# An attention and channel-mix block on eight cores: the string that interleaves the eight instruction streams is made anew

## The chip, the cores and the metric

The kernel runs on all eight cores of one Trainium2 chip. Each core takes a part of the queries and all of the keys, and no core waits for another. The time is the device time in microseconds (us) of the slowest core. On each core TensorE (PE) multiplies matrices into eight banks of PSUM, ScalarE (ACT), VectorE (DVE) and GpSimd (POOL) read and write beside it, and SyncE (SP) issues nearly all DMAs. The engines run their own instruction lists in order and meet at semaphores.

## What is computed

One transformer layer over 4096 tokens of 256 channels: layer norm, causal attention with 16 heads of 16 channels, residual; layer norm, a channel mix with a one-token shift, residual.

```python
def attn(x, wq, wk, wv, wo):                     # x: (1, 4096, 256), 16 heads
    q, k, v = x @ wq.T, x @ wk.T, x @ wv.T       # then split into heads
    scores = einsum('bhqd,bhkd->bhqk', qh, kh) / sqrt(16)
    attn = softmax(where(causal, scores, -10000.0))
    return ctx.reshape(B, S, D) @ wo.T
def ffn(x, W_r, W_k, W_v, mu_r, mu_k):
    xr = mu_r * x + (1.0 - mu_r) * x_prev
    xk = mu_k * x + (1.0 - mu_k) * x_prev
    return sigmoid(xr @ W_r.T) * (square(relu(xk @ W_k.T)) @ W_v.T)
x = x + attn(layernorm(x), wq, wk, wv, wo)
x = x + ffn(layernorm(x), W_r, W_k, W_v, mu_r, mu_k)
```

## The kernel before

The keys come in eight chunks of 512 tokens (`NT`). For each chunk VectorE takes the statistics (`stats`, L787 to L847), GpSimd makes the reciprocal deviation (`rstd`, L612) and scales the rows (`scale`, L625), TensorE turns them (`xturn`, L1025; ScalarE copies, L684), and projects them to keys (`project`, L1041) and values (`value`, L1061). A key projection comes in two halves. ScalarE copies each half to fp16 (the high part, L701), VectorE subtracts to get the low part (L855), and SyncE then places both in the tensor `keys` by six DMAs per chunk (`bands`, or one by one `band`, L472). The queries go the same way (L1020, L1030, L1041 with `wqT`). The weights wk, wq and wv are centred and scaled by VectorE (`wscale`, L826 and L829) and turned by TensorE (`wturn`, L1005) first. ScalarE writes the values of a chunk behind a memset of GpSimd (`ones`, L600). SyncE loads chunk j with `x_load` (L520), its rows of constants with `rows_load` (L528), and the weights of the second half with `late_load` (L551).

The attention runs in 16 units (R, g): four ranges of queries by four groups of heads. For each unit TensorE computes the scores against every key in steps of 512 (`max`, L1079, with the mask at L968), and VectorE reduces each to a row maximum (L873, remainders L871). At the end of a unit VectorE takes the negated maximum (`negmax`, L880), GpSimd splits it into two fp16 parts (L642 to L649), TensorE turns it (`turn_max`, L1092), ScalarE copies it and SyncE writes it into the queries (`m_load`, L562 and L564), so that the score matmuls that follow have the maximum subtracted. Then come the scores proper (`score`, L985), ScalarE's exponential (L730), and the sums of values (`pv`, L1150). When a range is done, `ctx_turn` (L1166; L888 and L890 on VectorE), `back`, `attn` (L1198, L900), the second layer norm, `mix`, `up`, `gate` and `down` finish its tokens.

`make_streams` writes these steps as eight lists: l (loads), k (keys), q (queries), v (values), m (maxima), s (scores), p (sums of values), f (the finishing steps). The string `ORDER`, 1015 letters, interleaves them: each letter takes the next step of its stream. `make_plan` gives the plan, and every engine walks the plan and issues its own part of each step. So one string sets the order on all five engines. It also sets which of the seven banks a step gets: in `attention_mix`, `take_banks` gives the bank that was taken longest ago, and TensorE waits until its last reader has released it.

Of the kernel before, what the change touches and what calls it, by code (L numbers as in the profile page):

```python
# [136 lines left out]
def make_streams():  # L137
# [51 lines left out]


ORDER = (
    "lkkkqlklklqlkqllkkkvkqlvkqkkklkvlllkkkvkqvkqkkqvkkkqqkkkkqvvvvklqqlkqkkvvlkkvklkklkvklmmmvvvvvmmmkkv",
    "mkmmkvmmmmkmmkmmkmmkkvmkkvmkmvmmmmkmmmmmkfkkkkkmmmlmmmmmmmmkkvmmssmmmmvvkmfmvmmsssmmmsssspkpmssmmmmp",
    "mpsssvssvmmmmkssmmppmskslmmppssmmkvsssmkssmppmmssssvmmmmkssspmpmssmmssmppmssmmmvssmmvmpssmpkmmmsspmm",
    "mssssfpmfmfsmsmmpssmmsspmsmsfpmmmmfkssssmmppfmmmssvmfffksspmmmkmmsmsfmmssfmssssmmpmmvmmssmfssmpmmmvs",
    "fmspssmmmmmmpfsspfmmmmssssmmppmssmsmmfsmfmmssmmpsmssfmspsmsmmvfsssmsmmpffpmpmmmfssffmmssmssmmfpsmsss",
    "mmpvfmmsskmsspmsmsfmmvmssssmmpmmmmssmppmssmfmmkvfmmmspsmmssmsmksmssmpmsmsmmpssssmlmpmssmssmmpmmsmmms",
    "pmmssmfvsspmmmspsmmssfsmskmmpmmssmpssmssmkmfmffmsmspsmsmmpssssmmpmssmmsspmmsmspmfmssmmmpmmsssspmmmmf",
    "mmssmsspmmssfssmmsmspssmmsfsmssmpmsmsmmppssmmvssmmmpmmmssmpssfssmmssmpmmmsssspmmmmssmmsspmmssmsspmsm",
    "smssmssmpmmssmsspmfmspsmmmsspmmssmsspmmssmssmpmfmssmmpmmsssspmmmsmsmmpssmmmpssmmssssmmmsspmmmspsmssp",  # L200
    "mmsmsfssmmssmpmmmssmfsspssmmmsspssmsmmmsfpmfffpssssffssssssmpppssssfpsssspsspssfsspsssssspsssspfsspf",
    "fpfpfffffffffff",
)

# [1112 lines left out]
```

## Time and profile before

| | us |
|---|---|
| median of 3 runs | 325.06 |
| lowest and highest run | 323.99, 325.91 |
| the profiled execution | 324.79 |
| its span on the slowest core | 323.1 |
| TensorE, VectorE, ScalarE, GpSimd busy in that span | 303.8, 244.3, 217.4, 63.1 |

A TensorE that shows busy is not at its peak, since the ends of its matmuls are modelled. The timelines give for every run of like instructions its start, its duration from first start to last end, how many there are, and in brackets the time that the engine had been idle and what ended it. The rows by stretch give the stretch, its length, the busy time and the number of instructions of PE, of PE's weight loads, of DVE, ACT and POOL, the granted clock of TensorE as a share of 2.4 GHz, the share of the DMA engines' time, and GB/s. Instructions of VectorE and ScalarE overlap a little, so the pace is read from start to start.

### The profile page before, as it was taken

The numbers are of one execution on the slowest core, as the hardware profiler recorded it, in microseconds if no ns is written. First come the engines' busy times: TensorE is split into PE (matmuls) and PEld (weight loads), VectorE is DVE, ScalarE is ACT, GpSimd is POOL, SyncE is SP. The second block draws the span as 40 slices with busy tenths as digits, with TensorE's granted clock in tenths as the row PEclk, the third lists the DMA queues.
The fourth block names the chain that finished last, engine by engine and source line by source line (L and its number), as shares of the span: only waits on it lengthen the run. The fifth ranks groups of instructions, "written<-read, shape, count | busy, mean of one in ns | idle before, by whom it ended". The sixth has DMA issues, their size and how long they took to land.

```text
span 323.1 us, 15259 instructions; the slowest of 8 cores (320.7 to 323.1 us)
## 1 busy us (share of the span) xinstructions
PE 303.8 (94%) x6796; PEld 212.7 (66%) x6796; DVE 244.3 (76%) x538; ACT 217.4 (67%) x317; POOL 63.1 (20%) x195
## 2 busy tenths in 40 slices
PE   8799997889999999999999999899999999999985
PEld 8545664555677676766666767667776676678763
DVE  3965444899868779798988989998998998971032
ACT  1334443333587886786778687888979988899932
POOL 5296312343121211102020101110101102020010
PEclk9759999999999999999999999999999999999999
DMA  6956999975723000000000110000000000000000
GB/s 161 297 136 97 142 146 144 184 133 162 113 53 90 6 4 4 4 18 21 19 4 6 36 35 26 21 18 6 21 4 4 20 4 4 2 4 10 17 2 17
DMA packets 10642, 17.76 MB, mean 55 GB/s; under 512 B 2202, under 2 KB 5226, under 8 KB 10554
## 3 DMA queue, kind: packets, MB, share of 16 engines
q1 hardware_dynamic: 10272, 16.63, 25.6%
q8 instruction: 54, 0.88, 1.2%
q0 software_dynamic: 160, 0.08, 0.2%
q14 instruction: 12, 0.10, 0.1%
q10 hardware_dynamic: 144, 0.07, 0.1%
HBM read 9.02 MB, written 0.53 MB: 30 GB/s over the span
## 4 chain that ended last, share of the span: by engine, by line
PE 59%; DVE 19%; ACT 7%; DMA 6%; issue 6%; SPq 2%; POOL 1%; POOLq 0%; DVEq 0%; ACTq 0%
PE ctx_ps L1150 16%; DVE row_max L873 12%; PE banks L1079 10%; PE banks L985 9%; PE banks L1041 8%; ACT probs L730 6%; PE banks L1061 5%; DMA values<-core_x 4%; PE banks L1198 3%; DVE bn L787 2%; DMA early<-core_wq 2%; PE banks L1217 2%; PE banks L1025 1%; SPq L472 1%; PE banks L1092 1%
## 5 line engine op out<-in xcount | busy, mean ns | idle before, releaser
L873 DVE TENSOR_REDUCE row_max<-banks 128x1 f32<-128x512 f32 x288 | 177.8, 681 | 19.3 <-PE banks L1079 12.7
L730 ACT ACTIVATE probs<-banks,pow_out 128x1008 f32<-128x1008 f32 (+3 forms) x164 | 162.2, 1040 | 26.6 <-PE banks L985 25.6
L1150 PE MATMUL ctx_ps<-probs,values 128*32 128x126 f32 (+1 forms) x2656 | 81.7, 264 | 0.5 <-POOL probs L660 0.4
L1079 PE MATMUL banks<-keys,queries 59*64 59x512 f16 (+3 forms) x704 | 77.9, 356 | 3.3 <-issue 2.1
L985 PE MATMUL banks<-queries,keys 59*64 59x126 f16 (+1 forms) x2656 | 69.5, 215 | 2.8 <-ACT probs L730 1.2
L1150 PEld LDWEIGHTS ctx_ps<-probs,values 128*32 128x32 f32 x2656 | 62.8, 109 | 13.4 <-issue 8.8
L985 PEld LDWEIGHTS banks<-queries,keys 59*64 59x64 f16 x2656 | 51.1, 106 | 21.8 <-issue 6.4
L660 POOL TENSOR_SCALAR_AFFINE_SELECT probs<-probs 62x126 f32<-62x126 f32 x64 | 18.7, 293 | 123.8 <-ACT probs L730 123.6
L1079 PEld LDWEIGHTS banks<-keys,queries 59*64 59x64 f16 x704 | 26.7, 105 | 23.5 <-issue 8.7
L1041 PE MATMUL banks<-shared,wkT 128*128 128x512 f32 x64 | 33.4, 660 | 1.5 <-DVE row_max L873 0.8
L1061 PE MATMUL banks<-wvT,shared 128*128 128x256 f32 x128 | 33.4, 392 | 0.0
L701 ACT CAST halves<-banks 128x512 f16<-128x512 f32 x16 | 9.4, 586 | 28.7 <-PE banks L1041 28.6
L1061 PEld LDWEIGHTS banks<-wvT,shared 128*128 128x128 f32 x128 | 22.5, 189 | 6.8 <-issue 3.5
L695 ACT COPY values<-banks 128x256 f32<-128x256 f32 x32 | 12.0, 374 | 16.4 <-PE banks L1061 12.6
L1041 PEld LDWEIGHTS banks<-shared,wkT 128*128 128x128 f32 x64 | 12.4, 207 | 14.1 <-issue 12.4
L855 DVE TENSOR_TENSOR halves<-banks,halves 128x512 f16<-128x512 f32 x16 | 11.0, 689 | 12.9 <-ACT halves L701 12.9
L642 POOL TENSOR_SCALAR neg_max<-neg_max 128x4 f32<-128x4 f32 (+1 forms) x16 | 3.3, 203 | 59.2 <-DVE neg_max L880 59.2
L612 POOL TENSOR_TENSOR rstd<-var_eps,half_minus 128x4 f32<-128x4 f32 (+1 forms) x10 | 9.7, 969 | 22.6 <-DVE var_eps L847 22.6
L625 POOL TENSOR_SCALAR values<-values,rstd 128x256 f32<-128x256 f32 x28 | 13.1, 484 | 0.5
L787 DVE BATCH_NORM_STATS2 bn<-values 128x6 f32<-128x256 f32 x32 | 11.2, 409 | 2.5 <-DMA values<-core_x 2.5
L968 PE MATMUL banks<-eye_big,tri 62*64 62x62 f16 (+1 forms) x144 | 12.0, 188 | 0.0
L888 DVE RECIPROCAL recip<-banks 126x16 f32<-126x16 f32 (+3 forms) x7 | 1.6, 224 | 12.4 <-PE banks L1166 12.2
(120 smaller groups left out, 233.3 us busy)
## 6 DMA issues: line engine op xcount, KB each, us to landing
keys<-halves SPq DMA_DIRECT2D x48, 128.0 KB, 4.5
values<-core_x SPq DMA_DIRECT2D x8, 512.0 KB, 12.9
keys<-core_key_rows SPq DMA_DIRECT2D x16, 88.0 KB
shared<-core_xqp SPq DMA_DIRECT2D x1, 640.0 KB, 9.7
queries<-ctx_sb SPq DMA_DIRECT2D x4, 144.0 KB, 6.5
queries<-max_turned SPq DMA_DIRECT2D x32, 1.0 KB
shared<-core_xq SPq DMA_DIRECT2D x4, 126.0 KB
out<-shared SPq DMA_DIRECT2D x4, 126.0 KB
```

Source lines behind the costliest of these rows:

```text
L625: last = nc.gpsimd.tensor_scalar(src[0:p], src[0:p], rstd[0:p, i:i + 1], 1.0, ALU.mult, ALU.mult)
L660: nc.gpsimd.affine_select(own, own, [[0, 2], [1, RC]], ALU.is_ge, 0.0, base=-1, channel_multiplier=-1)\
L695: nc.scalar.copy(dst, bank[:, 0:D].rearrange("p (h d) -> p h d", d=DK)).then_inc(v_ready, 1)
L730: nc.scalar.activation(probs[:, s % PSLOTS, :, 0:w], banks[:, low:low + 2, 0:w], ACT.Exp, scale=pow_out[:, 5:6]).then_inc(probs_ready, 1)
L787: last = nc.vector.bn_stats(bn[0:p, i], src)
L873: nc.vector.reduce_max(row_max[:, slot, e, n, c:c + 1], bank, AXX).then_inc(max_done, 1)
L968: return nc.tensor.matmul(dst, left, right, start=False, stop=True, tile_position=tile_position)
L985: last = nc.tensor.matmul(banks[head_rows(half, 64), bank_of[score] + e, at:at + TQ - first], keys_of(g, h, e, P * kb + 64 * half, 64), by ...
L1041: last = nc.tensor.matmul(bank, wT[name][:, c, P * oc:P * (oc + 1)], xqT[:, c, 0:QM] if which == "q" else xT[:, which, c], start=(c == 0), ...
L1061: last = nc.tensor.matmul(bank[:, 0:D], xT[:, j, c, P * k:P * (k + 1)], wT["wv"][:, c], start=(c == 0), stop=(c == NC - 1))
L1079: last = nc.tensor.matmul(bank[head_rows(x, 64), at:at + w], queries_of(g, x, e, slice(RS * r, RS * (r + 1))), keys_of(g, x, e, T * c, w), ...
L1150: last = nc.tensor.matmul(ctx_ps[32 * i:32 * i + 32, first:TQ], values[:, v0:v0 + 32], probs[:, slots[x], e, at:at + TQ - first], start=(k ...
```

## The change

The string `ORDER` is replaced by another one with the same count of every letter; it was made with durations of the placements as measured. No other line changes, no instruction is added or taken away, and within one stream the order of the steps stays. The first of the eleven rows, in the old and in the new form:

```diff
@@ -189,16 +189,16 @@

 ORDER = (
-    "lkkkqlklklqlkqllkkkvkqlvkqkkklkvlllkkkvkqvkqkkqvkkkqqkkkkqvvvvklqqlkqkkvvlkkvklkklkvklmmmvvvvvmmmkkv",
...
+    "kklkqlklqllklqklllkkkkqqvvklkklkkqlkkqvkkkkqkvqqlvkvkqvvkkvqlkqvkvqkvkvkkkkvvvkkkklvkkvlmmmmmlvlkkvk",
...
```

**Place 1, the first key projection.** TensorE, from the turn of the weight wk on: L1005 turns a weight (four transposes), L1025 a chunk, L1041 is the key projection (two matmuls a half), L1061 a value block. Before:

```order
3 L1005 MATMUL banks<-eye,early 128x128 x4
4 L1025 MATMUL banks<-eye,values 128x128 x8
5 L1041 MATMUL banks<-shared,wkT 128x512 x2
6 L1005 MATMUL banks<-eye,early 128x128 x4
7 L1041 MATMUL banks<-shared,wkT 128x512 x2
8 L1025 MATMUL banks<-eye,values 128x128 x8
9 L1061 MATMUL banks<-wvT,shared 128x256 x2
10 L1005 MATMUL banks<-eye,early 128x128 x4
11 L1020 MATMUL banks<-eye,shared 128x128 x4
12 L1061 MATMUL banks<-wvT,shared 128x256 x2
13 L1041 MATMUL banks<-shared,wkT 128x512 x4
```

and now:

```order
3 L1005 MATMUL banks<-eye,early 128x128 x4
4 L1025 MATMUL banks<-eye,values 128x128 x8
5 L1041 MATMUL banks<-shared,wkT 128x512 x4
6 L1005 MATMUL banks<-eye,early 128x128 x8
7 L1025 MATMUL banks<-eye,values 128x128 x8
8 L1020 MATMUL banks<-eye,shared 128x128 x8
9 L1030 MATMUL banks<-eye,shared 128x64 x2
10 L1061 MATMUL banks<-wvT,shared 128x256 x2
11 L1041 MATMUL banks<-shared,wkT 128x512 x2
12 L1061 MATMUL banks<-wvT,shared 128x256 x2
13 L1041 MATMUL banks<-shared,wkT 128x512 x2
```

The two halves of the first key projection stand together now, ahead of the turns of the other two weights (which are turned one behind the other, wq first), and all turns of chunk 1 and of the queries stand ahead of the first value block. At the same place GpSimd, whose L612 is an `rstd`, L625 a `scale` and L600 the memset for the first values, before:

```order
27 L612 TENSOR_TENSOR rstd<-var_eps,half_minus 128x4
28 L625 TENSOR_SCALAR values<-values,rstd 128x256 x4
29 L600 MEMSET values 128x64
30 L612 TENSOR_TENSOR rstd<-var_eps,half_minus 128x4
31 L625 TENSOR_SCALAR values<-values,rstd 128x256 x4
```

and now:

```order
27 L612 TENSOR_TENSOR rstd<-var_eps,half_minus 128x4
28 L625 TENSOR_SCALAR values<-values,rstd 128x256 x4
29 L612 TENSOR_TENSOR rstd<-var_eps,half_minus 128x4
30 L625 TENSOR_SCALAR values<-values,rstd 128x256 x4
31 L600 MEMSET values 128x64 x2
```

The memset moved behind the rstd and the scale of chunk 3, and now stands directly ahead of the next chunk's.

**Place 2, the first maxima.** TensorE; `x8` at L1061 are four value blocks, L1079 with L968 the maxima of the first unit. Before:

```order
25 L1041 MATMUL banks<-shared,wkT 128x512 x4
26 L1079 MATMUL banks<-keys,queries 64x512 x2
27 L968 MATMUL banks<-eye_big,tri 64x62 x2
28 L1079 MATMUL banks<-keys,queries 64x512 x2
29 L968 MATMUL banks<-eye_big,tri 64x62 x2
30 L1079 MATMUL banks<-keys,queries 64x512 x2
31 L1061 MATMUL banks<-wvT,shared 128x256 x8
32 L1079 MATMUL banks<-keys,queries 64x512 x4
33 L968 MATMUL banks<-eye_big,tri 64x62 x2
34 L1079 MATMUL banks<-keys,queries 64x512 x2
35 L968 MATMUL banks<-eye_big,tri 64x62 x2
36 L1025 MATMUL banks<-eye,values 128x128 x4
```

and now:

```order
22 L1025 MATMUL banks<-eye,values 128x128 x4
23 L1061 MATMUL banks<-wvT,shared 128x256 x4
24 L1025 MATMUL banks<-eye,values 128x128 x4
25 L1061 MATMUL banks<-wvT,shared 128x256 x2
26 L1041 MATMUL banks<-shared,wkT 128x512 x4
27 L1061 MATMUL banks<-wvT,shared 128x256 x2
28 L1079 MATMUL banks<-keys,queries 64x512 x2
29 L968 MATMUL banks<-eye_big,tri 64x62 x2
30 L1079 MATMUL banks<-keys,queries 64x512 x2
31 L968 MATMUL banks<-eye_big,tri 64x62 x2
32 L1079 MATMUL banks<-keys,queries 64x512 x6
33 L968 MATMUL banks<-eye_big,tri 64x62 x2
```

The four value blocks of chunk 2, which stood between the third and the fourth maximum, are now spread over the rows ahead of the first one.

**Place 3, the end of unit (3, 1).** VectorE, one piece of the difference; L880 ends the unit, L888 and L890 belong to the `ctx_turn` of range 2:

```order
-L873 TENSOR_REDUCE row_max<-banks 128x1 x20
+L873 TENSOR_REDUCE row_max<-banks 128x1 x19
+L871 TENSOR_REDUCE row_max<-banks 128x1 x2
+L880 TENSOR_REDUCE neg_max<-row_max 128x2x2
 L888 RECIPROCAL recip<-banks 126x16
 L890 TENSOR_TENSOR early<-banks,recip 126x256
-L873 TENSOR_REDUCE row_max<-banks 128x1 x3
-L871 TENSOR_REDUCE row_max<-banks 128x1 x2
-L880 TENSOR_REDUCE neg_max<-row_max 128x2x2
 L873 TENSOR_REDUCE row_max<-banks 128x1 x30
```

The pair L888 and L890 moved from three maxima ahead of the unit's end to directly behind it. At the end of unit (1, 2) such a pair moved the other way. Ahead of the turn of the maxima TensorE's work changed at six ends of units: at (2, 1) from `up`, a score, `gate` and `down` to `gate` and `down`.

On SyncE the first two key placements now have the rows of chunk 2 between them, so that chunk 5's load stands directly behind the second; the late weights moved from behind the placement of chunk 4 to behind the first `m_load` of range 1, and the single placements of chunks 6 and 7 moved up, those of chunk 7 by 40 to 71 entries of the string but for the first, which moved back by 14. Chunk 6's statistics on VectorE moved behind the first two maxima of unit (0, 1).

## Rows read from the trace of the kernel before

**Rows 1.** Spans and mean granted clock of the cores:

```profile
core 0: 322.6 us, clock 0.995
...
core 2: 320.7 us, clock 0.993
...
core 5: 323.1 us, clock 0.984
```

**Rows 2.** Busy time by stretch, core 0; then clock, DMA share, GB/s:

```profile
50.00:84.00 34.00, 29.91 (x248) 18.12 (x252) 27.37 (x61) 11.33 (x26) 9.67 (x33) 1.00 0.91 160
...
120.00:288.00 168.00, 164.14 (x4612) 115.56 (x4606) 154.09 (x297) 135.29 (x171) 18.33 (x70) 1.00 0.05 14
288.00:323.00 35.00, 28.93 (x726) 22.58 (x718) 7.03 (x23) 22.86 (x38) 2.94 (x10) 1.00 0.04 11
```

**Rows 3.** Timeline of TensorE, core 0 (start, duration, instruction, idle before):

```profile
13.81 1.98 PE L1041 MATMUL banks<-shared,wkT 128*128 128x512 f32 x4 [0.78 <-ACT shared L684]
19.11 0.63 PE L1005 MATMUL banks<-eye,early 128*128 128x128 f32 x4 [3.31 <-DVE early L829]
19.57 2.91 PE L1041 MATMUL banks<-shared,wkT 128*128 128x512 f32 x4
22.27 1.74 PE L1025 MATMUL banks<-eye,values 128*128 128x128 f32 x8
```

**Rows 4.** Busy time by stretch, core 0, with the granted clock:

```profile
20.00:24.00 4.00, 4.00 (x13) 2.49 (x12) 2.28 (x9) 1.53 (x3) 3.90 (x8) 0.57 0.31 115
```

**Rows 5.** Timeline of VectorE, core 0:

```profile
20.80 0.68 DVE L855 TENSOR_TENSOR halves<-banks,halves 128x512 f16<-128x512 f32 x1
...
23.74 0.40 DVE L826 TENSOR_SCALAR q_factor<-pow_out 128x2 f32<-128x2 f32 x1
24.17 0.73 DVE L829 TENSOR_SCALAR early<-early,wq_mean_var,q_factor 128x256 f32<-128x256 f32 x2
```

**Rows 6.** Timeline of GpSimd, core 0:

```profile
26.98 0.21 POOL L600 MEMSET values<- 128x64 f32 x1
...
28.42 1.85 POOL L625 TENSOR_SCALAR values<-values,rstd 128x256 f32<-128x256 f32 x4
```

**Rows 7.** Timeline of ScalarE, core 0:

```profile
27.29 0.37 ACT L695 COPY values<-banks 128x256 f32<-128x256 f32 x1 [2.65 <-POOL values L600]
```

**Rows 8.** Timeline of TensorE around the first maxima, core 0:

```profile
50.98 0.42 PE L1079 MATMUL banks<-keys,queries 59*64 59x512 f16 x4 [1.50 <-issue]
...
51.56 3.72 PE L1061 MATMUL banks<-wvT,shared 128*128 128x256 f32 x16
...
60.42 0.33 PE L1092 MATMUL banks<-eye_h,max_parts 128*4 128x128 f16 x3 [0.87 <-POOL max_parts L649]
```

**Rows 9.** Timeline of VectorE around the first maxima, core 0:

```profile
55.66 1.89 DVE L873 TENSOR_REDUCE row_max<-banks 128x1 f32<-128x512 f32 x3 [2.32 <-PE banks L968]
...
59.13 0.18 DVE L880 TENSOR_REDUCE neg_max<-row_max 128x6 f32<-128x24 f32 x1
61.35 1.41 DVE L787 BATCH_NORM_STATS2 bn<-values 128x6 f32<-128x256 f32 x4 [2.04 <-DMA values<-core_x]
...
63.28 3.67 DVE L873 TENSOR_REDUCE row_max<-banks 128x1 f32<-128x512 f32 x6
```

**Rows 10.** Timeline of VectorE, core 2:

```profile
59.15 1.41 DVE L787 BATCH_NORM_STATS2 bn<-values 128x6 f32<-128x256 f32 x4 [0.65 <-DMA values<-core_x]
```

**Rows 11.** Timeline of VectorE at three ends of units, core 5:

```profile
120.47 1.29 DVE L873 TENSOR_REDUCE row_max<-banks 128x1 f32<-128x512 f32 x2 [1.27 <-PE banks L1079]
...
170.34 0.41 DVE L940 SCALAR_TENSOR_TENSOR shared<-shared,banks 17x256 f32<-17x256 f32 x1 [1.46 <-PE banks L1198]
...
247.32 1.29 DVE L873 TENSOR_REDUCE row_max<-banks 128x1 f32<-128x512 f32 x2 [1.45 <-PE banks L1079]
```

**Rows 12.** Timeline of SyncE's DMA issues, core 0:

```profile
74.48 0.41 SPq L551 DMA_DIRECT2D late<-core_wo  x1
...
78.25 3.82 SPq L472 DMA_DIRECT2D keys<-halves  x6
```

More of the change, by code:

```diff
@@ L191 @@
 ORDER = (
-    "lkkkqlklklqlkqllkkkvkqlvkqkkklkvlllkkkvkqvkqkkqvkkkqqkkkkqvvvvklqqlkqkkvvlkkvklkklkvklmmmvvvvvmmmkkv",
[L193 to L201, printed above, removed]
+    "kklkqlklqllklqklllkkkkqqvvklkklkkqlkkqvkkkkqkvqqlvkvkqvvkkvqlkqvkvqkvkvkkkkvvvkkkklvkkvlmmmmmlvlkkvk",
+    "vmvmmmmmmmkkmmmlmvmkkmkvkkmkkvmkmkmmmmmmmmmkkkkkmmmlmmmmmmmmkkvmmmmssmkvmkmssmmvsmmmssmsspmmssmvpppm",
+    "mkmssvsmkmfssmmssmppmsmsmmpssmmvspmssmmssppkssmmmmpmsspsvmmssmsmsppssmmmsskpmspsmmmfkmssmpssmmmfvkmm",
+    "mssfpmssmfmmsmspssmmssfmfmfpssmmpmkssmmpmmssmmpvfffmsskvmmsmmmssspmmfmmssmmfkssmmpsspmmfssmmvssmmmps",
+    "smmmpmssmmfvmssfmmmsmsmmpfmsmspmfssmmmfmsmpspsskmmssfpsmsssmmpmfssmvffmsspfkmmmpssmmffmssmmmkfssmpms",
+    "msmmpmssfsmsmssmpmmvssmmpssmmvfmsmsmmmpmmmssffsspmmmmpmsmsvssmmssmmmpssssmmpmmssmmsspkkmsmmsmsspmssm",
+    "mmssssmmppmfmmmssmvmpsmmmsmpslsssmmfpmssmsmsmffpfssmssmmpmssmmsspmmssmsspmpmssmmfmmssmsspmmssfmmssmm",
+    "mssmpmmssmmpssmmsspmsmsfssmssmmpssmmsmsppmsmfsmmvssmmpssmmssmpmmssmmmpssssmpmfmmmmssmmpssmmsspmssmfm",
+    "ssssmmpmssmmssmppsmsmmsspmmmssssmpmmssmmsspmmssmssmpmmmsssspmmmssmfmmpsmmmspssmmssmssmpmspsmssmfmssm",
+    "mssmpmssmmsspfssmmmsspmmsmsssmpmsmmmmfssspfmpffssssffssssspsssppssmssfpsssspssssppsssssffsspssspssfp",
     "fpfpfffffffffff",
```

## The prediction

> **What bounds the kernel now.** I read the spans of all cores first [rows 1], then the busy time of each engine by stage [rows 2], then each engine's own timeline around the places where the new string moves steps. The profiled execution took 324.79 us against a median of 325.06 us of the three runs, and its slowest core spans 323.1 us, so some 1.7 us lie around the span; I take them as unchanged and add every difference to 324.79.
>
> The stages in [rows 2] say who sets the pace. From 50 to 84 us VectorE is busy 27.37 of 34 us, with its losses in the first 14 us; from 120 to 288 us VectorE is busy 154.09 of 168 us and TensorE shows 164.14, so both are nearly full; from 288 us VectorE is done with its maxima and TensorE and ScalarE finish the scores. In the long middle the chain is VectorE's: one row maximum every 0.61 us (six in 3.67 us) [rows 9], 288 of them beside the remainders, and a hole at the end of each unit. So whatever is lost or won before 84 us should stay to the end. The cores show it: chunk 6's statistics begin at 61.35 us on core 0 [rows 9] and at 59.15 us on core 2 [rows 10], 2.2 us apart, and the spans are 322.6 and 320.7 us, 1.9 us apart [rows 1]. I work the front out on core 0, one of the late ones.
>
> **The front, part by part.** All instructions stay, so nothing is saved but waiting.
>
> (a) The second half of the first key projection is moved ahead of the turns of the weights wq and wv. In the kernel before TensorE waits 3.31 us for VectorE's scaled wv, turns it from 19.11 us, and only then runs that half from 19.57 to 22.48 us [rows 3]. In the new order the half follows the first at 15.8 us and ends at 15.8 + 1.98 = 17.8 us. But then the turn of wq waits for VectorE: the low half ends at 21.4 us (the next instruction may start 0.61 us after 20.80), and wq's factor and its two scalings, 0.43 us (24.17 less 23.74) and 0.73 us, stand right behind it [rows 5]. They end at 22.6 us. TensorE then idles from 17.8 to 22.6 us, 4.8 us in one piece instead of 3.31 us.
>
> (b) From 22.6 us TensorE has the same work ahead as it had at 22.27 us, and wv's turn in addition, 19.57 - 19.11 = 0.46 us [rows 3]. So it is 0.4 + 0.5 = 0.9 us behind, and gets back 0.7 us where the eight transposes at 22.27 us took 1.74 us at a clock that was still partly halved (1.04 us is my estimate at the full clock, 0.13 us each). Behind by 0.2 us, if the clock is full.
>
> (c) The clock. On core 0 the granted clock averages 0.57 from 20 to 24 us [rows 4], so it stood at 1.2 GHz for 3.4 us, in which TensorE worked throughout, after the long wait; the projection half took 2.91 us, its sister at 2.4 GHz 1.98 us [rows 3]. With 4.8 us of idleness I expect the same fall, now over the turns of the weights, of chunk 1 and of the queries: 3.4 us at half rate do the work of 1.7 us. Cost 1.7 us; from below 0, if the clock is full again by 22.6 us; from above 2.4 us, if it is half for the whole 4.8 us of work behind an idleness of that length. I take 1.7 us, the fall the row shows.
>
> The Trainium skill, "TensorE: Matmul & The Clock Gate", section "HAM oscillation — how this bites in real kernels", says that a wait inside a matmul stream re-throttles the clock and that each burst behind such a wait then starts cold. The trace agrees [rows 3, 4]. By that rule alone the burst behind the longer wait starts cold too, and the sum is as in (c); without it the front would gain.
>
> (d) The values memset. On GpSimd the memset that lets ScalarE write the first value block moved behind the next rstd and scale: it ran at 26.98 us, and the scale ahead of it now ends at 28.42 + 1.85 = 30.3 us [rows 6]. ScalarE already waited for it, until 27.29 us [rows 7], and would now wait some 3.3 us longer, with seven steps of TensorE behind it before the banks are full: some 8 us of matmuls from about 27 us, so no bank runs out. Key projection 1 gets its high copy no earlier than 31.7 us. Cost 0 on TensorE.
>
> (e) The four value blocks between the first maxima now stand ahead of them. In the kernel before TensorE idled 1.50 us until the placements had landed (50.98 us), then ran the first maxima and four value blocks in 3.72 us, and VectorE waited 2.32 us for its fourth maximum, at 55.66 us [rows 8, 9]. Now TensorE reaches the first maximum at 50.98 - 1.50 + 0.2 + 3.5 + 1.7 = 54.9 us, all placements landed. Behind it stand five maxima, two turns and three value blocks mixed with the rest, 0.6 + 0.9 + 2.6 + 0.8 = 4.9 us; VectorE ends the unit's last reduction 0.9 us after that, 60.7 us. GpSimd's parts and the turn of the maxima cost 1.1 us (60.42 less 59.31) [rows 8, 9] and the first maximum of the next unit 0.7 us more: 62.5 us.
>
> (f) Chunk 6's statistics are moved behind the first two maxima of that unit, and so no longer wait for the transfer (2.04 us of idleness, until 61.35 us [rows 9]). 62.5 + 2 x 0.61 = 63.7 us, and the statistics' 1.9 us: 65.6 us. The kernel before had the same three things done at 63.28 + 1.22 = 64.5 us. **The front costs 1.1 us** (bounds: -0.6 without the fall of the clock, +1.8 with 2.4 us of it).
>
> (g) SyncE. The seven late loads, 3.8 us of issuing from 74.48 us, stood ahead of the placement of chunk 5 at 78.25 us [rows 12]; they now stand some 20 us later. No row shows anyone waiting for chunk 5's placement, and the weights are first used behind the end of unit (1,2), at 120 us [rows 11], so 0 either way. Chunk 7's placements move up past 40 to 70 entries of the string, ahead of nothing that SyncE would then be late for. 0.
>
> **The middle.** Sixteen units end with: last reduction, GpSimd's parts, turn, first maximum of the next unit. The bare hole is about 1.45 us, as ahead of 247.32 us [rows 11]. A hole is filled if other VectorE work stands in it, and widened if TensorE arrives late at the turn. By the new string:
> - end of unit (3,1), at 247.32 us: the context's reciprocal and product stand in the hole, 0.2 + 0.4 us: -0.6.
> - end of (1,2), at 120.47 us (1.27 us of idleness behind that same pair [rows 11]): the pair left it: +0.6.
> - end of (2,1), at 170.34 us: 1.46 us of idleness ahead of the down product and 0.8 us of work, against 1.45 us in all. TensorE came to the turn through up, score, gate, down (3.3 us); up and score now stand earlier: -0.5.
> - end of (1,0): a value sum and a score less ahead of the turn: -0.4. Of (1,3) and (2,0): -0.2 each. Of (2,2): one value block out, two scores and a value sum in: +0.4.
>
> Sum -0.9 us. Bounds: 0, if TensorE, which is as full as VectorE [rows 2], only shifts its waits; -1.8, twice the sum, if small holes go too. I take -0.9. Tail: the same steps in nearly the same order, 0.
>
> **Sum:** 324.79 + 1.1 - 0.9 = 325.0; against the median 325.06 + 0.2 = 325.3, and I say 325.2 us.
>
> **Rivals.**
> 1. *The clock does not fall again* (or is full at 22.6 us). For: the idle time begins earlier, so the fall may pass within it. Against: the three cores of [rows 1] all show a mean granted clock under 1, and the wait grows. Then the front gives -0.6 us, the middle -0.9 to -1.8: 322.7 to 323.6 us, 323.2 us.
> 2. *Slower: the half clock covers the whole run from the turns of the weights to the first projection of chunk 1, and TensorE is the bound in the middle.* Place: core time 22.6 to 28 us. Price: 2.4 us of the clock, front +1.8, middle 0: 326.9 us. It decides from the point where the middle's gain falls under 0.2 us or the half stretch passes 4 us.
> 3. *Chunk 6 still sets the pace.* Its load stands behind all placements of chunk 2, and these wait for a projection that comes 1.7 us later. If it lands after 63.7 us (2.3 us later than now), each us is paid: 326 us or so at 1 us. For: the DMA engines are full there. Against: chunk 2's key rows left the queue ahead of chunk 5's load.
> 4. *The string does nothing*: the order on the chip differs but the same engine sets every stage: 325.1 us. It falls within the forecast's range.
>
> **How the numbers follow.** Forecast with rival 4: 0.45. Rival 1: 0.27. Rivals 2 and 3 together: 0.28. A measurement of this kernel can tell some 0.5% (1.6 us) from no change, so "same" is 323.4 to 326.7 us. Rival 1 lies just beyond the lower bound in most of its range, rivals 2 and 3 around the upper one; a fifth of either falls inside, and about as much of the forecast falls outside. Faster 0.28, same 0.44, slower 0.28. The range reaches to 322.3 (rival 1 with the larger middle) and 327.8 us (rival 2 with a us of rival 3). The likeliest case alone: 323.9 to 326.4 us.
>
> **What would show each step.** (a) TensorE idle for 4 to 5 us ahead of the second L1005 on core 0; (c) PEclk near 0.5 in the 3.4 us behind it, and x transposes of 1.7 us for eight; (e) no L873 wait of 2.3 us at 55 us, a first maximum at 54 to 55 us; (f) no VectorE wait on the DMA of values at 61 us; middle: 1.45 us holes at the ends of (1,0) and (2,1), and 166.5 instead of 167.3 us between the first maximum of (1,3) and the last reduction. Wrong if the first maximum comes at 53 us, or if the stretch from 120 to 288 us changes by more than 2 us.

## The result, and the profile after

| | before | after |
|---|---|---|
| median | 325.45 us of 4 runs | 347.67 us of 4 runs |
| lowest and highest | 323.99, 325.91 | 345.17, 348.2 |
| profiled execution, its longest span | 324.79, 323.1 | 347.49, 345.8 |

The kernel is slower by a ratio of 1.070 (95% interval 1.064 to 1.076). The forecast was 325.2 us with a range to 327.8 us, so it missed by far. Every execution of the kernel after had two to eight cores with the lowered clock described below, so its median stands for that.

Spans and mean granted clocks of the profiled execution, for [rows 1]:

```profile
core 0: 324.6 us, clock 0.983
core 1: 329.6 us, clock 0.978
core 2: 328.4 us, clock 0.983
core 3: 324.7 us, clock 0.979
core 4: 345.8 us, clock 0.894
core 5: 343.6 us, clock 0.895
```

There are two differences: cores 4 to 7 are 20 to 25 us longer than before at a mean clock of 0.89 to 0.90, and cores 0 to 3 are 2 to 8 us longer, with almost the full clock. Busy time by stretch of core 5 (columns as in [rows 2]):

```profile
32.00:60.00 28.00, 27.50 (x109) 17.82 (x109) 10.46 (x30) 10.03 (x22) 6.07 (x12) 0.81 0.90 146
75.00:190.00 115.00, 113.65 (x2334) 76.31 (x2332) 89.85 (x181) 73.42 (x116) 19.39 (x75) 0.81 0.19 41
195.00:288.00 93.00, 90.96 (x2722) 64.96 (x2718) 85.35 (x160) 78.11 (x93) 9.38 (x38) 1.00 0.04 11
```

and of core 0 in the same execution, for [rows 2]:

```profile
32.00:60.00 28.00, 26.20 (x142) 17.48 (x140) 13.48 (x35) 11.45 (x26) 6.34 (x13) 1.00 1.01 152
60.00:67.00 7.00, 5.75 (x39) 2.88 (x39) 4.68 (x15) 0.84 (x2) 2.09 (x7) 0.76 0.94 143
75.00:190.00 115.00, 112.11 (x2768) 77.31 (x2767) 99.48 (x197) 83.49 (x128) 18.32 (x76) 1.00 0.17 39
120.00:288.00 168.00, 164.60 (x4667) 115.31 (x4665) 154.09 (x299) 136.72 (x175) 18.85 (x73) 1.00 0.05 14
```

In 75 to 190 us TensorE looks equally full on both cores, 113.65 and 112.11 us, but core 5 gets through 2334 matmuls and core 0 through 2768. On core 5 the granted clock is 0.81, which is neither 2.4 nor 1.2 GHz. It fell to that at 31.8 us, while TensorE had worked without a pause since 22.3 us, and came back to 1.00 at 194.7 us, while TensorE was still full; in between it stood at one half for 6.8 us from 67 us. From 195 us on the cores keep the same pace.

The Trainium skill, "TensorE: Matmul & The Clock Gate", Part 1, section "Seeing it yourself", describes a limit on peak current that takes a whole die to 13/16 (0.8125, 1.95 GHz) when a third core of it starts dense matmuls, and holds while the load lasts. The size of the level agrees with the rows, 0.81. That it takes a whole die and lasts as long as the load is not what the runs below show.

The front on core 0, TensorE (start, duration, instruction, idle before), for [rows 3, 8]:

```profile
14.84 6.28 PE L1041 MATMUL banks<-shared,wkT 128*128 128x512 f32 x8 [0.68 <-ACT shared L684]
22.58 1.07 PE L1005 MATMUL banks<-eye,early 128*128 128x128 f32 x8 [1.46 <-DVE early L829]
...
53.48 0.42 PE L1079 MATMUL banks<-keys,queries 59*64 59x512 f16 x4
...
61.25 0.48 PE L1092 MATMUL banks<-eye_h,max_parts 128*4 128x128 f16 x3 [2.37 <-POOL max_parts L649]
...
63.19 1.73 PE L1061 MATMUL banks<-wvT,shared 128*128 128x256 f32 x4
```

VectorE, for [rows 9]:

```profile
59.96 0.18 DVE L880 TENSOR_REDUCE neg_max<-row_max 128x6 f32<-128x24 f32 x1
62.39 1.29 DVE L873 TENSOR_REDUCE row_max<-banks 128x1 f32<-128x512 f32 x2 [2.25 <-PE banks L968]
63.59 1.40 DVE L787 BATCH_NORM_STATS2 bn<-values 128x6 f32<-128x256 f32 x4
...
65.51 2.48 DVE L873 TENSOR_REDUCE row_max<-banks 128x1 f32<-128x512 f32 x4
```

ScalarE, for [rows 7]:

```profile
30.21 0.37 ACT L695 COPY values<-banks 128x256 f32<-128x256 f32 x1 [3.76 <-POOL values L600]
```

On this core the front ended where the forecast had it: the turns of the weights start at 22.58 us (22.6 forecast), the next unit at 62.39 (62.5), and the statistics are done by 65.5 (65.6). The first maximum in between did not: it came at 53.48 us (54.9). Two things were not in the forecast. TensorE waits 2.37 us for the parts of the maxima, where it had waited 0.87 us [rows 8], and from 61.0 us the clock is at one half for 3.4 us (0.76 in the stretch from 60 to 67 us; four matmuls of L1061 take 1.73 us). And other cores are later: VectorE's first maximum on core 1 came at 50.58 us before and at 56.71 us after.

### The profile page after: what moved, and what is told of

It reads as the page before. It is cut to its first block, busy times and chain, and to the rows that moved or that the text cites. A ratio compares the mean times of both kernels' runs of the same rounds, so it can differ in the third digit from the quotient of the medians.

```text
span 345.8 us, 15263 instructions; the slowest of 8 cores (324.6 to 345.8 us)
## 1 busy us (share of the span) xinstructions
PE 326.2 (94%) x6796; PEld 227.0 (66%) x6796; DVE 246.3 (71%) x538; ACT 218.9 (63%) x317; POOL 63.3 (18%) x195
## 4 chain that ended last, share of the span: by engine, by line
PE 71%; DVE 13%; ACT 6%; issue 4%; DMA 4%; POOL 1%; SPq 1%; POOLq 0%; ACTq 0%; DVEq 0%
PE ctx_ps L1150 18%; PE banks L1079 12%; PE banks L1041 10%; PE banks L985 10%; PE banks L1061 9%; DVE row_max L873 9%; ACT probs L730 4%; DMA values<-core_x 4%; PE banks L1198 3%; PE banks L1025 2%; PE banks L1217 2%; PE banks L1092 1%; DVE bn L787 1%; PE banks L968 1%; DVE shared L929 1%
## 5 line engine op out<-in xcount | busy, mean ns | idle before, releaser
L1150 PE MATMUL ctx_ps<-probs,values 128*32 128x126 f32 (+1 forms) x2656 | 86.6, 273 | 0.4 <-issue 0.3
L1079 PE MATMUL banks<-keys,queries 59*64 59x512 f16 (+3 forms) x704 | 81.1, 380 | 1.3 <-DVE shared L929 0.3
L985 PE MATMUL banks<-queries,keys 59*64 59x126 f16 (+1 forms) x2656 | 74.0, 220 | 1.4 <-DVE row_max L873 0.7
L1150 PEld LDWEIGHTS ctx_ps<-probs,values 128*32 128x32 f32 x2656 | 66.1, 113 | 13.9 <-issue 10.4
L985 PEld LDWEIGHTS banks<-queries,keys 59*64 59x64 f16 x2656 | 54.1, 109 | 20.5 <-DVE row_max L873 5.8
L1079 PEld LDWEIGHTS banks<-keys,queries 59*64 59x64 f16 x704 | 27.1, 110 | 21.5 <-issue 7.0
L1061 PE MATMUL banks<-wvT,shared 128*128 128x256 f32 x128 | 39.6, 446 | 0.0
L1041 PE MATMUL banks<-shared,wkT 128*128 128x512 f32 x64 | 35.7, 701 | 1.8 <-ACT shared L684 1.2
L1061 PEld LDWEIGHTS banks<-wvT,shared 128*128 128x128 f32 x128 | 26.0, 218 | 8.9 <-issue 5.4
L1041 PEld LDWEIGHTS banks<-shared,wkT 128*128 128x128 f32 x64 | 13.3, 219 | 15.9 <-issue 12.9
L625 POOL TENSOR_SCALAR values<-values,rstd 128x256 f32<-128x256 f32 x28 | 13.0, 485 | 0.7
L612 POOL TENSOR_TENSOR rstd<-var_eps,half_minus 128x4 f32<-128x4 f32 (+1 forms) x10 | 9.7, 971 | 14.7 <-DVE var_eps L847 14.7
L1025 PEld LDWEIGHTS banks<-eye,values 128*128 128x128 f32 x64 | 9.2, 163 | 4.3 <-issue 3.2
L968 PE MATMUL banks<-eye_big,tri 62*64 62x62 f16 (+1 forms) x144 | 11.8, 199 | 0.0
```

The costliest lines, as they stand in the source:

```text
L625: last = nc.gpsimd.tensor_scalar(src[0:p], src[0:p], rstd[0:p, i:i + 1], 1.0, ALU.mult, ALU.mult)
L968: return nc.tensor.matmul(dst, left, right, start=False, stop=True, tile_position=tile_position)
L985: last = nc.tensor.matmul(banks[head_rows(half, 64), bank_of[score] + e, at:at + TQ - first], keys_of(g, h, e, P * kb + 64 * half, 64), by ...
L1025: last = nc.tensor.transpose(bank[:, P * k:P * (k + 1)], x_in[:, which, k, P * c:P * (c + 1)], eye[:])
L1041: last = nc.tensor.matmul(bank, wT[name][:, c, P * oc:P * (oc + 1)], xqT[:, c, 0:QM] if which == "q" else xT[:, which, c], start=(c == 0), ...
L1061: last = nc.tensor.matmul(bank[:, 0:D], xT[:, j, c, P * k:P * (k + 1)], wT["wv"][:, c], start=(c == 0), stop=(c == NC - 1))
```

## The experiments

The question was which part of the string brings the stretches at 0.81, and what makes up the rest. In the diffs `old` and `new` are the plans that the two strings give; `+ old[:88], then new` means the first 88 steps old and all the others in the new order. The runs were made on four chips, called A to D here, each beside the kernel before; for the kernel after the record names no chip. "Long" counts executions in which at least two cores had a mean clock under 0.92; they took 337 us or more. The ratio is that of the executions that were not long, except for the kernel after and e13, which had none; where the cell is empty the record has no ratio.

| kernel | chip | time in us, median | ratio to before | long |
|---|---|---|---|---|
| before | A, B, C, D | 325.25 and 324.33, 325.05, 324.66, 325.16 | | 0 of 26, 2 of 26, 0 of 13, 0 of 21 |
| after | | 347.67 | 1.070 | 5 of 5 |
| e1_old_front | A | 330.78 | 1.020 | 0 of 4 |
| e2_new_start | A | 343.59 | | 4 of 5 |
| e3_half_moved | A | 323.59 | 0.996 (0.994 to 0.998) | 0 of 10 |
| e4_values_moved | A | 324.90 | 1.000 | 1 of 10 |
| e5_wv_first | B | 325.44 | 1.002 | 0 of 10 |
| e6_wq_first | B | 326.86 | 1.006 | 0 of 5 |
| e7_old_to_165 | B | 325.31 | 1.001 | 0 of 10 |
| e8_stats_moved | B | 326.14 | 1.004 (1.002 to 1.006) | 0 of 10 |
| e9_new_start_again | A | 344.73 | | 5 of 6 |
| e10_after_wv_first | A | 337.27 | 1.015 without the long ones | 2 of 4 |
| e11_old_start | A | 329.12 | 1.012 (1.008 to 1.017) | 0 of 4 |
| e12_half_new_tail | A | 332.00 | 1.023 (1.020 to 1.026) | 0 of 4 |
| e13_new_start_third | C | 344.19 | 1.057 | 6 of 6 |
| e14_wv_first_again | C | 341.76 | 0.997 without the long ones | 8 of 11 |
| e15_wq_first_again | C | 343.65 | | 6 of 6 |
| e16_one_swap | C | 329.96 | 1.015 (1.010 to 1.020) | 0 of 4 |
| e17_half_tail_165 | D | 324.23 | 0.997 (0.994 to 0.999) | 1 of 11 |
| e18_half_tail_512 | D | 324.21 | 0.996 (0.994 to 0.998) | 2 of 11 |

### Where in the string

```diff
e1   + old[:88], then new
e2   + new[:53], then old
e3   + project 0,1 directly behind project 0,0
e4   + value 2,0 to 2,3 ahead of the first max
```

> Steps 0 to 87 of the plan in the old order (up to the third maximum of the first unit), all the others in the new order. Theory A, that the order of the front makes the cores of a die work at a granted clock of 0.81 from 32 to 195 us: no core shows a 0.81 stretch, spans 320 to 323 us, time 323 to 325 us. Theory B, that the new order behind the first maxima does it: cores of a die with 0.81 and some 344 us, time 345 to 348 us.

> Steps 0 to 52 in the new order (up to the second half of key projection 1), all others in the old order. Theory A1, that the start alone does it (the long wait to 22.3 us on all cores, and then turns, value blocks and projections without a pause): 0.81 from about 32 us on at least two cores in each run, 345 to 348 us. Theory A2, that it takes the four value blocks ahead of the first maxima: 325 to 327 us and no core at 0.81.

> The old string with one step moved: the second half of the first key projection directly behind the first half, ahead of the turn of wv. TensorE then waits for wv from 17.8 to about 19 us and no longer. Theory A1 in the form that the moved half does it: 345 us. If the 4.8 us of waiting of the new order are needed, or the denser stretch behind them: 324 to 326 us.

> The old string with the four value blocks of chunk 2 ahead of the first maximum. Theory A2: 0.81 on some cores, 345 to 348 us. Otherwise the price of step (e) of the prediction alone: the first maxima start at about 53.2 us in place of 51, nobody waits 2.3 us for the fourth, and the time is 325 us, plus or minus 1 us.

The first 53 steps of the new string are enough for the long executions: 343.59 us, 4 of 5. The one that was not long took 323.95 us, so the new start without the stretch costs nothing. With the old front there is no long execution, but the time is 330.78 us, 5.5 us over the kernel before; neither theory had that. The moved half alone gains 0.4%. The moved value blocks alone cost nothing (0.997 to 1.003), and one of ten executions was long.

### Which part of the start, and which part of the rest

```diff
e5   + new[:53], then old; wturn wq behind wturn wv and xturn 1,0 and 1,1
e6   + e3, and wscale wq ahead of project 0,1, wturn wq ahead of wturn wv
e7   + old[:166], then new
e8   + stats 6 behind the first two max of unit (0,1)
```

> As the run with steps 0 to 52 in the new order, but wv and chunk 1 are turned ahead of wq, so that TensorE's long wait, which ends on all cores within 1 us of 22 us (1.5 to 5.2 us long in the kernel after), is broken up. Theory B1, that the common long wait followed by a common start brings the 0.81 stretch: it is gone, 323 to 325 us. Theory B2, that it is the unbroken run of turns, values and projections behind it (in the run with the new start TensorE has no pause over 0.15 us from 22.5 to 57 us on any core): 0.81 on some cores in most executions, 343 us.

> The old order with the half of the first key projection moved ahead and wq turned ahead of wv, scaled as in the new order: the long wait of the new start, with the old order of value blocks, turns and projections behind it. Theory B1: 0.81 on some cores in most executions, 343 us. Theory B2 in the form that the order behind matters: 324 to 325 us, no core at 0.81.

> Steps 0 to 165 in the old order (all of range 0's maxima), the rest new. The run with steps 0 to 87 old and the rest new took 330.8 us. If its 5.5 us are lost between the third maximum and the end of range 0 (chunk 6's statistics and two value blocks moved out of the hole at the end of the first unit), this one takes 325 us or less: range 1 gives back up to 1.5 us of loss, the stretch from the first maximum of (1,3) to the last reduction is 1 to 1.5 us shorter than 167.3 us. If the loss is in range 1 and behind, 328 to 330 us.

> The old order with one thing moved: chunk 6's statistics behind the first two maxima of unit (0,1). Step (f) of the prediction, made on core 0, would have this a gain of up to 0.8 us (the 2.04 us of waiting for the transfer go, 1.22 us of maxima stand ahead instead). Against it: on the cores whose load lands early (core 1 waits 0.88 us) the statistics lay in the hole at the end of the unit and are now paid in full, +0.6 to +1.3 us there. So: the late cores the same, the early ones 1 us later, time 325 to 326 us.

On this chip neither e5 nor e6 had a long execution, while two of 26 of the kernel before were long. The profiles showed what chip A's had not: short stretches at 0.81 even in kernels with the old front, as in e7, core 0 and then core 4:

```profile
36.00:42.00 6.00, 6.00 (x19) 3.26 (x19) 0.97 (x2) 1.50 (x4) 0.69 (x2) 0.82 1.04 158
...
36.00:42.00 6.00, 6.00 (x25) 3.86 (x24) 2.27 (x4) 2.40 (x5) 0.00 (x0) 1.00 1.06 158
```

They lasted 4 to 6 us on cores 0 to 3 in e7. So e5 and e6 could not be set against e2, which had run on another chip. Without a long stretch e6 still costs 0.6%. The statistics alone (e8) cost 0.4%, 1.1 us, which speaks against step (f) and is close to the 325 to 326 us expected. The new order behind range 0 (e7) comes out even.

```diff
e9   + e2 again, beside the next three
e10  + new; wturn wq behind wturn wv and xturn 1,0 and 1,1
e11  + old[:55], then new
e12  + e3's order up to the first max of (1,3), then new
```

> The kernel with steps 0 to 52 in the new order once more, beside the next three on one chip, since chips may differ in this. Theory B (the order of the start brings long stretches at a granted clock of 0.81): 343 us in most executions here too. If it now takes 324 to 326 us, the chip decides as well, and the comparison with the run that turned wv first, made on another chip, says nothing by itself.

> The kernel after with one step moved: the turn of wq behind the turns of wv and chunk 1. Theory B1, that TensorE's long wait which ends on all cores at nearly the same time brings the long 0.81 stretches: none over 16 us is left, 328 to 331 us (the spans of the cores that stayed at full clock in the kernel after were 324.6 to 329.6 us, and 1.7 us lie around them). Theory B2, that the unbroken run behind it does it: 345 us.

> Steps 0 to 54 of the plan old, all others new, so that the front's second part is new too (value blocks of chunk 2 ahead of the first maxima). Theory B: no long 0.81 stretch, 327 to 331 us, as with the whole front old (330.8 us). If the middle of the front alone can bring it: 345 us.

> The best of both: the old order with the half of the first key projection moved ahead (323.6 us), and the new order from the first maximum of unit (1,3) on, where the new order took 165.8 us to the last reduction against 167.3 us. 323.6 less 1.5 is 322.1 us. If the gain of the new tail goes into waits elsewhere: 323.6 us.

On chip A the new start is long in 9 of 11 executions. Exchanging two turns in the kernel after (e10) leaves two executions of four without a long stretch, at 328.88 and 330.22 us. With the old start ahead (e11) none of four is long, at 329.12 us. So the new order costs 4 to 6 us without the long stretches. e12 took 10 us more than expected and opened a question of its own, below.

Most of this is seen in e11. Busy time by stretch on cores 0, 2 and 3, on which VectorE starts the first maximum within 0.2 us (52.77, 52.91 and 52.84 us):

```profile
58.00:72.00 14.00, 11.14 (x93) 6.14 (x94) 10.96 (x33) 3.83 (x8) 5.11 (x17) 0.88 0.70 120
...
58.00:72.00 14.00, 11.07 (x63) 5.93 (x63) 10.03 (x27) 3.36 (x7) 4.83 (x16) 0.76 0.60 103
...
58.00:72.00 14.00, 10.24 (x102) 5.79 (x103) 11.99 (x35) 3.83 (x8) 5.99 (x18) 1.00 0.72 133
```

and TensorE there, core 2 and then core 3:

```profile
60.20 0.48 PE L1092 MATMUL banks<-eye_h,max_parts 128*4 128x128 f16 x3 [2.37 <-POOL max_parts L649]
62.15 2.07 PE L1061 MATMUL banks<-wvT,shared 128*128 128x256 f32 x4
64.62 2.70 PE L1041 MATMUL banks<-shared,wkT 128*128 128x512 f32 x4
...
60.12 0.33 PE L1092 MATMUL banks<-eye_h,max_parts 128*4 128x128 f16 x3 [2.36 <-POOL max_parts L649]
61.23 1.13 PE L1061 MATMUL banks<-wvT,shared 128*128 128x256 f32 x4
62.58 1.99 PE L1041 MATMUL banks<-shared,wkT 128*128 128x512 f32 x4
```

The new order leaves nothing for TensorE between the end of unit (0,0) and its turn, so it waits 2.4 us on all eight cores; before, a value block stood there and the wait was 0.87 us [rows 8]. Within or just behind the 2.4 us the clock fell to one half on seven of the eight cores of e11, for 3.4 to 6.8 us, and not on core 3. From the first maximum to the start of range 1 core 3 takes 31.0 us, core 0 32.1, core 2 33.2, and core 4, with a second half stretch from 76 us, 35.3. So the halved clock goes with 1 to 4 us here, and the slowest core sets the time: core 4's span is 328.6 us against 322.8 of core 3. In e8, where only the statistics were moved, the wait stayed at 0.87 us and no core shows a half stretch there. The value block alone was not moved, so that its absence brings the fall is read from the traces and not shown by a run of its own.

### The wait or the order behind it, on one chip

```diff
e13  + e2 again
e14  + e5 again
e15  + e6 again
e16
-value 5,3
 half 1,0,1,0
+value 5,3
```

> The kernel with steps 0 to 52 in the new order, as the control of the next two on the same chip. In two runs on one chip it had long stretches at 0.81 in 9 of 11 executions (343 to 345 us, once 359 us). The same here if it is the order; 324 to 326 us with stretches of 5 us at most if it is that chip.

> The new start with wv and chunk 1 turned ahead of wq, beside the new start itself on one chip. Theory B1 (a long common wait, then a common start without a pause): long stretches in fewer executions than the control, 324 to 326 us. Theory B2 (the order behind the wait): as many as the control.

> The old order with the long wait of the new start (4.7 us on most cores), beside the new start on one chip. Theory B1: long stretches at 0.81 in most executions, 343 us. Theory B2, that the dense order behind the wait is needed as well: 325 to 327 us.

On chip C all three have long executions: 6 of 6, 8 of 11, 6 of 6, and the kernel before has none of 13. The dense order of turns and value blocks behind the wait is not needed, since e15 has the old one. TensorE's long wait is not needed either: e14 has it broken up (on core 0 of its profiled execution into pieces of at most 1.3 us, where the kernel before waits 3.31 us in one [rows 3]) and is still long in 8 of 11. The share of core pairs that fall is 11 of 44 in e14, against 12 of 24 in e13 and 9 of 24 in e15; so few executions do not show that breaking up the wait lowers it. Neither theory is the whole of it. What e14 and e15 share with the new start and not with e3 (0 of 10, on chip A) is that wq is scaled ahead of the low part of the second half. That was not tried alone, and e3 was not run on chip C. The cause is narrowed to the start, and within it stays open.

Busy time by stretch in e13, core 0 and then core 2:

```profile
32.00:60.00 28.00, 28.00 (x109) 17.59 (x108) 11.62 (x31) 9.70 (x23) 5.96 (x12) 0.81 0.94 143
60.00:190.00 130.00, 128.55 (x2524) 85.80 (x2522) 101.19 (x208) 79.29 (x128) 23.84 (x89) 0.81 0.22 46
195.00:288.00 93.00, 89.61 (x2676) 64.28 (x2680) 85.07 (x158) 77.08 (x93) 9.80 (x38) 1.00 0.06 17
...
32.00:60.00 28.00, 27.13 (x156) 17.42 (x155) 15.04 (x45) 11.19 (x25) 7.09 (x19) 1.00 1.04 155
60.00:190.00 130.00, 127.37 (x2994) 87.13 (x2992) 114.10 (x228) 91.88 (x141) 24.50 (x90) 1.00 0.22 48
```

Cores 0 and 1 have it, 2 and 3 of the same die do not (spans 340.4, 339.9 against 319.8, 321.4 us). It starts at about 31.5 us and lasts 161.2 us on both. Over all executions it came on pairs, (0,1), (2,3), (4,5) or (6,7), never on one core of a pair. In this execution the price is 340.4 - 319.8 = 20.6 us: 161 us at 0.81 do the work of 131, and two thirds of the missing 30 us reach the end.

### The banks

> Not the front, but the banks: the kernel before with two neighbouring steps of the string exchanged, the last value block of chunk 5 and the first half of a score pair. Theory P: a score takes two neighbouring banks of seven, all other steps one, always those that were taken longest ago, so one exchange shifts which banks all later scores get. By the table of banks, of 164 pairs 48 had one of their banks taken again within four takes in the kernel before, 28 in the kernel after, 74 in the run with the new tail that took 332 us, and 74 here: 329 to 332 us. If the order alone counts and not the banks: 325 us, no change.

The exchange of two neighbouring steps costs 329.96 - 324.66 = 5.3 us. A score takes two neighbouring banks and all other steps one, so one exchange decides which banks all later scores get. From the rule in `take_banks` I counted, of the 164 pairs of banks for scores, those of which a bank had been taken within the last four takes: 48 in the kernel before, 28 in the kernel after and in e7 and e17, 39 in e18, 74 in e12 and e16. With 74 TensorE more often runs into banks that ScalarE and VectorE still read. The scores of range 3 on core 0, 200 to 285 us, in the kernel before (idle time of TensorE ahead of L985, us and times, by what ended it):

```profile
  DVE row_max L873: 4.3, 12
  ACT probs L730: 2.7, 8
```

in e16, whose order is the same from the exchange at step 279 on:

```profile
  DVE row_max L873: 7.0, 16
  ACT probs L730: 6.5, 16
```

So TensorE waits 6.5 us more in this stretch, far behind the exchange, and VectorE takes 89.1 us from the end of unit (2,3) to its last reduction, against 85.8. In e12:

```profile
  ACT probs L730: 8.8, 18
  DVE row_max L873: 8.4, 20
```

and in e17, whose order in this stretch is that of e12:

```profile
  DVE row_max L873: 2.2, 8
  ACT probs L730: 1.8, 6
```

From the first maximum of (3,0) to the last reduction e12 takes 90.0 us and e17 84.1; before it was 84.2. The count is a rough guide: 28 is no faster than 48 (e7, 1.001), and with the same 74 e12 lost more than e16.

```diff
e17  + e3's order up to step 164, then new
e18  + e3's order up to step 511, then new
```

> The half of the first key projection moved ahead, old order to the end of range 0's maxima, new order from there. With the old half in its place the same string took 325.3 us (ratio 1.001), so the moved half's 0.4% should give 324.0 us. 28 of 164 pairs get a bank back within four takes. If the gain of the moved half does not carry: 325.3 us.

> The half moved ahead, old order to unit (2,2), and new order from step 512 on, a place chosen by the table of banks: 39 of 164 pairs get a bank back within four takes (48 in the kernel before, 74 where the new order was taken up at step 312 and the time was 332 us). If the banks explain those 8 us, this one loses nothing against the moved half alone and keeps what the new order gains late: 322.5 to 323.6 us. If it is the joint itself that costs, 328 us or more.

Both take 0.3 to 0.4% less than the kernel before, as the moved half alone does. The place where the two orders meet costs nothing at step 512, and cost 8.4 us against e3 at step 312. Together with e16, which has no such place and still lost 5.3 us, this says that it was the banks. What the new order gains late does not show on top of the moved half: 324.2 against 325.2 us on chip D is e3's gain over again. Of the versions here e3 is the one to keep, with one step of the string moved.

## Why the prediction was wrong, point by point

- **(a), (b)** Half right. TensorE resumed at 22.58 us, as worked out, but had idled for 1.46 us and not 4.8 on core 0: the clock was at one half from 13.2 to 20.0 us, and the projections ended at 21.1 us. Cores 2, 4 and 6 did idle for 4.4 to 5.2 us.
- **(c) is the step that failed.** It priced a return of the half clock at 1.7 us, with bounds of 0 and 2.4. On core 0 the half clock lay over the projections and was hidden by the wait; on core 2 it stood from 20.0 to 26.8 us, and TensorE had started again at 21.84 us:

```profile
20.00:26.00 6.00, 4.16 (x20) 4.19 (x21) 4.26 (x14) 2.23 (x4) 5.80 (x12) 0.50 0.84 177
...
21.84 1.94 PE L1005 MATMUL banks<-eye,early 128*128 128x128 f32 x8 [5.19 <-DVE early L829]
```

Five us of work at half rate make 2.5 us, an estimate from these rows, so the half clock was mis-sized by about 1 us. The error of some 20 us is that the step, and rival 2 with it, knew only full and half: no row of the kernel before shows 0.81, and no rival had a third level. e2, e9 and e13 show that the first 53 steps bring it: 15 of 17 executions, in which the cores that have it are 19 to 22 us longer than the others (four cores 36 us in the one of 359.26 us). Why these steps bring it stays open.
- **(d)** Right: ScalarE waited 3.76 us until 30.21 us, and TensorE had no pause until 49 us.
- **(e)** Its end on core 0 was right by 0.1 us, and by luck: the first maximum came 1.4 us early, where (c)'s 1.7 us were not paid, and the way from there to the next unit took 8.9 us instead of 7.6. At 53.48 us the first maximum lies nearer to the 53 us that were to show the forecast wrong than to the 54 to 55 that were to show it right. e4 shows the moved value blocks to be free (ratio 1.000). What the step left out is that the turn now has 2.4 us of idleness ahead of it, and that the clock is at one half around it.
- **(f)** Right on core 0, 65.5 us, by the luck of (e), and wrong as a choice of core. There the statistics had waited 2.04 us for their load [rows 9]; on the cores whose load is early (0.65 us of waiting on core 2 [rows 10]) they had filled the hole at the end of the unit. e8 measures 1.1 us for it on the slowest core.
- **(g)** No wait for the late loads shows on core 0. But range 1, worth +0.2 us in the sum (-0.4 and +0.6), cost more: from its first maximum to that of (1,3) e7's core 0 takes 36.8 us against 35.6, and the kernel after's 37.1. In e7 TensorE stands 1.04 us and 0.52 us in front of value sums (L1150) there.
- **The middle** took, on core 0, 81.7 us from (1,3) to (3,0) and 84.1 us from there to the last reduction, against 83.1 and 84.2 before, a gain of 1.5 us where the terms for this part make 1.1 (and 166.5 against 167.3 us, among the signs, 0.8). VectorE's idle time at the ends of units came out as worked out at (2,1), 1.46 to 0.82 us, and at (3,1), 1.46 to 0.92. It did not at (1,0), 1.69 to 1.77 where 0.4 was to be gained, nor at (2,2), 1.00 to 1.09 where 0.4 was to be lost; (3,0), not named, grew by 0.2. So the sum is near the gain in part by luck. How much of it the banks made (28 pairs against 48) no run shows.
- **Rivals 1 and 3** did not decide anything: the clock did fall, and chunk 6's statistics no longer waited for their load. Rival 2 had the right place, the clock behind 22.6 us, and a price of 2.4 us.

On core 0 the sum is 1.4 + 1.5 - 1.5 = 1.4 us for front, range 1 and the rest up to the last reduction, and its span grew by 2.0 us. Without the stretch at 0.81 the kernel would take 329 to 330 us (e10), outside the range by 1 to 2 us; the stretch adds the other 18.

## What to carry to other kernels

Price an edit on every core and take the slowest: a step that waits on one core fills a hole on another, and a sum made on one core can come out right to 0.1 us and still say nothing of the time. Ahead of any reordering of an eight-core front, ask how the clock will answer to it, and run it often enough, on more than one chip, to see whether executions fall apart into two times. Where banks are handed out in the order of the plan, compare the table of reuse before and after: one exchange of two steps cost 5 us over the remaining 200.

## What the runs showed of the hardware

- A granted clock of 0.81 for 161.2 us in e13 (on both cores of the pair), 161.3 us in e15. In the kernel after, where it was broken by a half stretch of 3.4 to 6.8 us, it was over 162.8 us behind its start on core 5. In e13 it ended while TensorE was as full as before (89.61 of the 93 us from 195 us on), and the other two cores of the die kept 1.00 with the same work. By the rule of the Trainium skill cited above the whole die would stay low as long as the load lasts; here the measurement decides.
- Chips seem to differ: the same two kernels were long in 14 of 17 executions on chip C and in 0 of 15 on chip B, where short stretches of 4 to 15 us appeared instead (also in e7 and e8). Each of the two chips had one set of runs, so the chip is not told from the time of the runs.
- The kernel before, too, was long in 2 of 86 executions, and e4, e17 and e18 in 4 of 32, so the new start makes frequent what can happen without it.
- One execution of e9 took 359.26 us, with four cores at a mean clock of 0.81 to 0.82 and two at 0.90.
